# Attention stage of a five-stage graph network: one output unit moved to the end of the unit list, the norm done in the buffer of x, a third buffer of folded rows

### What is the reference?

```python
def gat_layer(x, graph, W, b):
    h = x @ W
    s = jnp.einsum('bnd,bmd->bnm', h, h) * graph
    s = jnp.where(s == 0.0, NEG_INF, s)
    a = jax.nn.softmax(s, axis=2)
    return jnp.einsum('bnm,bmd->bnd', a, h) + b
heads = jax.vmap(lambda W, b: gat_layer(flow_x, graph, W, b))(Wh, bh)
cat = jnp.moveaxis(heads, 0, 2).reshape(B, N, H * D)
x = jax.nn.leaky_relu(cat, negative_slope=0.01)
out = gat_layer(x, graph, W_out, b_out)
L1 = jax.nn.leaky_relu(out, negative_slope=0.01)
...
x = _layernorm(x + L1, axis=-1)
```

### Which lines change?

The list of units loses the empty place, and the output unit of sample 5 moves from behind head 3 of sample 6 to the place behind (7,7): the list now ends with (7,7), output 5, output 6, output 7. For this the folded rows have three buffers instead of two. The residual, the centring and the scaling are written into `x_rows` instead of `y`, the squares into `h_rows` instead of a buffer of their own, and the output is stored from `x_rows`. The waits follow: `x_rows` is loaded again when its store has landed, `y` is written again once the residual before has read it, and `h_rows` is written after the squares were reduced and squared into after its store has landed. The last three stores stand at the end. For (7,7) alone ScalarE makes the negative part (`fall`) and GpSimd adds the part to the folded rows (`gather`) one or two tiles earlier. In GpSimd's program the residual of one output unit now stands behind the last steps of the norm of the unit before.

```diff
--- before.py
+++ after.py
@@ -984,7 +984,7 @@
         x_fold = [sb(f"g_x_fold{k}", [P, HN]) for k in range(2)]
         x_value = [sb(f"g_x_value{k}", [P, BLOCKS, C]) for k in range(2)]
         h_rows = sb("g_h_rows", [P, 4, 2, C])
-        h_fold = [sb(f"g_h_fold{k}", [P, HN]) for k in range(2)]
+        h_fold = [sb(f"g_h_fold{k}", [P, HN]) for k in range(3)]
         h_value = sb("g_h_value", [P, BLOCKS, C])
         query = [sb(f"g_query{k}", [P, N]) for k in range(2)]
         tile = [sb(f"g_tile{k}", [P, N]) for k in range(SLOTS)]
@@ -997,7 +997,7 @@
         below = sb("g_below", [P, NT, GROUPS, ROWS])
         part = sb("g_part", [P, HN])
         y = sb("g_y", [P, 4, 2, C])
-        sq = sb("g_sq", [P, 4, 2, C])
+        sq = h_rows
         mean = sb("g_mean", [P, NT])
         var = sb("g_var", [P, NT])
         rstd = sb("g_rstd", [P, NT])
@@ -1010,15 +1010,15 @@
         for b in range(BATCH):
             for h in range(HEADS):
                 units.append((b, h))
-                if h == 3 and 1 <= b < BATCH - 1:
+                if h == 3 and 1 <= b < BATCH - 2:
                     units.append((b - 1, "out"))
+        units.append((BATCH - 3, "out"))
         units.append((BATCH - 2, "out"))
-        units.append(None)
         units.append((BATCH - 1, "out"))
         LAST = len(units) - 1
 
         def real(u):
-            return 0 <= u <= LAST and units[u] is not None
+            return 0 <= u <= LAST
 
         def index(u):
             return sum(1 for w in range(u) if real(w))
@@ -1040,10 +1040,10 @@
 
         def at_once(u):
 
-            return is_head(u) and not real(u + 2)
+            return is_head(u) and u == place(BATCH - 1, HEADS - 1)
 
         def later(u):
-            return is_head(u) and real(u + 2)
+            return is_head(u) and not at_once(u)
 
         def joins(u):
             return sum(1 for w in range(u) if later(w))
@@ -1060,7 +1060,7 @@
 
         def score_rhs(u):
             b, h = units[u]
-            return h_fold[b % 2] if h == "out" else x_fold[b % 2]
+            return h_fold[b % 3] if h == "out" else x_fold[b % 2]
 
         def value(u):
             b, h = units[u]
@@ -1086,6 +1086,11 @@
                     for g in range(GROUPS):
                         sp.dma_start(x_value[b % 2][g * ROWS:(g + 1) * ROWS, :, :],
                                      x_in[b].rearrange("(m p) c -> p m c", p=ROWS)).then_inc(e["g_v_loaded"], 16)
+
+                def store_out(b):
+                    sp.wait_ge(e["g_norm"], 7 * (b + 1))
+                    for f in range(2):
+                        sp.dma_start(x_out[b].rearrange("(f j p) c -> f p j c", f=2, p=P)[f], x_rows[b % 3][:, :, f, :]).then_inc(e["g_stored"], 16)
 
                 for k in range(2):
                     half = slice(k * C, (k + 1) * C)
@@ -1109,7 +1114,7 @@
                         if b >= 2:
                             sp.wait_ge(e["g_mixed"], index(place(b - 2, HEADS - 1)) + 1)
                         if b >= 3:
-                            sp.wait_ge(e["g_norm"], 7 * (b - 2))
+                            sp.wait_ge(e["g_stored"], 32 * (b - 2))
                         load_x(b)
 
                     sp.wait_ge(e["g_hT_copied"], b)
@@ -1121,13 +1126,10 @@
                     for g in range(GROUPS):
                         sp.dma_start(h_value[g * ROWS:(g + 1) * ROWS, :, :],
                                      h_dram[b - 1].rearrange("(m p) c -> p m c", p=ROWS)).then_inc(e["g_h_loaded"], 16)
-                    if b >= 2:
-                        sp.wait_ge(e["g_norm"], 7 * (b - 1))
-                        for f in range(2):
-                            sp.dma_start(x_out[b - 2].rearrange("(f j p) c -> f p j c", f=2, p=P)[f], y[:, :, f, :]).then_inc(e["g_stored"], 16)
-                sp.wait_ge(e["g_norm"], 7 * BATCH)
-                for f in range(2):
-                    sp.dma_start(x_out[BATCH - 1].rearrange("(f j p) c -> f p j c", f=2, p=P)[f], y[:, :, f, :]).then_inc(e["g_stored"], 16)
+                    if 2 <= b <= BATCH - 2:
+                        store_out(b - 2)
+                for b in range(BATCH - 3, BATCH):
+                    store_out(b)
                 sp.wait_ge(e["g_stored"], 32 * BATCH)
 
             @block.tensor
@@ -1202,7 +1204,7 @@
                 def turn_hidden(b):
                     pe.wait_ge(e["g_hidden"], HEADS * (b + 1))
                     for j in range(4):
-                        mm = nc.tensor.transpose(ps_m[:, BANK_X, j * P:(j + 1) * P], h_fold[b % 2][:, j * P:(j + 1) * P], ident[:, :])
+                        mm = nc.tensor.transpose(ps_m[:, BANK_X, j * P:(j + 1) * P], h_fold[b % 3][:, j * P:(j + 1) * P], ident[:, :])
                     mm.then_inc(e["g_hT_ready"], 1)
 
                 def out_rows(u):
@@ -1364,7 +1366,7 @@
                         if i == 0 and is_head(u - 2):
                             add_bias(u - 2, 0)
                             add_bias(u - 2, 1)
-                        if i == 1 and is_head(u - 2):
+                        if i == (0 if at_once(u - 2) else 1) and is_head(u - 2):
                             fall(u - 2, 0)
                             fall(u - 2, 1)
                         if i == 1:
@@ -1385,12 +1387,14 @@
                                 act.wait_ge(e["g_hT_ready"], b + 1)
                                 if b >= 1:
                                     act.wait_ge(e["g_h_stored"], 32 * b)
+                                if outs(u - 3) >= 1:
+                                    act.wait_ge(e["g_reduced"], 2 * outs(u - 3))
                                 nc.scalar.activation(h_rows[:, :, :, :].rearrange("p j f c -> p (j f c)"), ps_m[:, BANK_X, :],
                                                      ACT.Copy).then_inc(e["g_hT_copied"], 1)
                             if is_out(u - 2):
                                 act.wait_ge(e["g_o_ready"], outs(u - 2) + 1)
                                 if outs(u - 2) >= 1:
-                                    act.wait_ge(e["g_stored"], 32 * outs(u - 2))
+                                    act.wait_ge(e["g_norm"], 7 * (outs(u - 2) - 1) + 1)
                                 nc.scalar.activation(y[:, :, :, :].rearrange("p j f c -> p (j f c)"), ps_m[:, BANK_X, :],
                                                      ACT.Copy).then_inc(e["g_o_copied"], 1)
 
@@ -1405,18 +1409,20 @@
 
                     o = outs(u)
                     b = units[u][0]
+                    rows = x_rows[b % 3][:, :, :, :]
                     if step == 0:
                         pool.wait_ge(e["g_o_leaky"], o + 1)
-                        ins = nc.gpsimd.tensor_tensor(y[:, :, :, :], y[:, :, :, :], x_rows[b % 3][:, :, :, :], ALU.add)
+                        ins = nc.gpsimd.tensor_tensor(rows, y[:, :, :, :], rows, ALU.add)
                     if step == 1:
                         pool.wait_ge(e["g_reduced"], 2 * o + 1)
                         ins = nc.gpsimd.tensor_scalar(mean[:, :], mean[:, :], 1.0 / C, None, ALU.mult)
                     if step == 2:
                         pool.wait_ge(e["g_norm"], NORM * o + 2)
-                        ins = nc.gpsimd.tensor_tensor(y[:, :, :, :], y[:, :, :, :], spread(mean), ALU.subtract)
+                        ins = nc.gpsimd.tensor_tensor(rows, rows, spread(mean), ALU.subtract)
                     if step == 3:
                         pool.wait_ge(e["g_norm"], NORM * o + 3)
-                        ins = nc.gpsimd.tensor_tensor(sq[:, :, :, :], y[:, :, :, :], y[:, :, :, :], ALU.mult)
+                        pool.wait_ge(e["g_h_stored"], 32 * sum(1 for at in HIDDEN_AT if at <= u + 3))
+                        ins = nc.gpsimd.tensor_tensor(sq[:, :, :, :], rows, rows, ALU.mult)
                     if step == 4:
                         pool.wait_ge(e["g_reduced"], 2 * o + 2)
                         ins = nc.gpsimd.tensor_scalar(var[:, :], var[:, :], 1.0 / C, EPS, ALU.mult, ALU.add)
@@ -1425,7 +1431,7 @@
                         ins = nc.gpsimd.tensor_tensor(rstd[:, :], var[:, :], minus_half[:, :], ALU.pow)
                     if step == 6:
                         pool.wait_ge(e["g_norm"], NORM * o + 6)
-                        ins = nc.gpsimd.tensor_tensor(y[:, :, :, :], y[:, :, :, :], spread(rstd), ALU.mult)
+                        ins = nc.gpsimd.tensor_tensor(rows, rows, spread(rstd), ALU.mult)
                     ins.then_inc(e["g_norm"], 1)
 
                 def invert(u, i):
@@ -1455,10 +1461,10 @@
                     b, h = units[u]
                     pool.wait_ge(e["g_part_copied"], heads(u) + 1)
                     if h == 0:
-                        nc.gpsimd.tensor_copy(h_fold[b % 2][:, :], part[:, :]).then_inc(e["g_hidden"], 1)
+                        nc.gpsimd.tensor_copy(h_fold[b % 3][:, :], part[:, :]).then_inc(e["g_hidden"], 1)
                     else:
                         pool.wait_ge(e["g_hidden"], heads(u))
```

(12 more changed lines are left out.)

### Where does the old version spend its time?

One profiled execution on the slowest core, in us unless ns is written; L12 is line 12 of the kernel. 1 busy time (PEld: TensorE's weight loads), 2 busy tenths in 40 slices (PEclk: granted clock), 3 DMA queues, 4 the chain that ended last, 5 costly groups with the idle time before them and its releaser, 6 DMA issues. The chain is left out here.

```text
span 3135.9 us, 66240 instructions
## 1 busy us (share of the span) xinstructions
PE 2674.5 (85%) x27523; PEld 1197.9 (38%) x27523; DVE 2441.0 (78%) x2722; ACT 1990.6 (63%) x2728; POOL 2014.2 (64%) x1480
## 2 busy tenths in 40 slices
PE   3877878878748999999999999999999759599997
PEld 2311212111123444444444444444444347374443
DVE  4699998988829899899998899988998511331998
ACT  1488887878727888888878878788788511120110
POOL 0489888888737788888878788787888523300000
PEclk6999999999878999999999999999999879789999
DMA  5000000000032002020020200202010130410000
GB/s 185 7 1 8 1 8 8 8 8 1 7 71 48 2 2 36 2 39 2 2 39 2 39 2 5 36 2 39 2 22 2 18 94 1 96 27 0 4 11 14
DMA packets 179988, 70.54 MB, mean 22 GB/s; under 512 B 165090, under 2 KB 174562, under 8 KB 179682
## 3 DMA queue, kind: packets, MB, share of 16 engines
q1 hardware_dynamic: 179682, 66.22, 10.1%
HBM read 51.52 MB, written 14.68 MB: 21 GB/s over the span
## 5 line engine op out<-in xcount | busy, mean ns | idle before, releaser
L1510 DVE CUSTOM_DVE_ANT_0 g_tile<-g_ps_s,g_fence 128x1024 f32<-128x1024 f32 x576 | 705.3, 1225 | 168.2 <-PE g_ps_s L1144 97.3
L1522 DVE STREAM_TRANSPOSE g_turned<-g_tile 128x1024 f32<-128x1024 f32 x576 | 714.3, 1240 | 2.0 <-POOL g_tile L1447 1.9
L1301 ACT ACTIVATE g_tile<-g_tile,g_least 128x1024 f32<-128x1024 f32 x576 | 658.6, 1145 | 76.7 <-DVE g_least L1510 76.7
L1447 POOL TENSOR_TENSOR g_tile<-g_tile,g_row_inv 128x1024 f32<-128x1024 f32 x360 | 682.6, 1896 | 28.2
L393 POOL TENSOR_TENSOR h_weighted<-h_elu,h_coef 128x1024 f32<-128x1024 f32 x256 | 605.9, 2373 | 117.5 <-DVE h_elu L928 106.1
L1144 PE MATMUL g_ps_s<-g_x_fold,g_query 64*128 64x512 f32 x2048 | 567.7, 639 | 11.3 <-DVE g_least L1510 10.2
L1176 PE MATMUL g_ps_m<-g_turned,g_x_value 32*64 32x256 f32 x16384 | 525.1, 383 | 22.1 <-issue 18.2
L1441 POOL TENSOR_TENSOR g_row_inv<-g_row_sum,g_minus_one 128x1 f32<-128x1 f32 x576 | 322.3, 560 | 290.4 <-ACT g_tile L1301 288.7
L1176 PEld LDWEIGHTS g_ps_m<-g_turned,g_x_value 32*64 32x64 f32 x16384 | 343.5, 131 | 305.9 <-issue 264.1
L594 PE MATMUL h_ps_c<-h_hT,h_pick 64*64 64x512 f32 x2048 | 292.2, 642 | 161.1 <-DVE h_shifted L910 160.9
L910 DVE SCALAR_TENSOR_TENSOR h_shifted<-h_ps_c,h_agg,h_beta 128x1024 f32<-128x1024 f32 x256 | 327.3, 1279 | 45.0 <-PE h_ps_c L594 36.9
(11 more groups left out here) (328 smaller groups left out, 3113.9 us busy)
## 6 DMA issues: line engine op xcount, KB each, us to landing
g_x_value<-x SPq DMA_DIRECT2D x32, 256.0 KB, 6.4
g_h_value<-g_hidden SPq DMA_DIRECT2D x32, 256.0 KB, 6.0
a_adj<-in_adj SPq DMA_DIRECT2D x8, 512.0 KB, 6.5
adjT<-a_adjT SPq DMA_DIRECT2D x8, 512.0 KB
h_adjT<-adjT SPq DMA_DIRECT2D x1, 4096.0 KB, 17.8
g_graph<-in_adj SPq DMA_DIRECT2D x8, 512.0 KB, 6.9
c_adjT<-adjT SPq DMA_DIRECT2D x1, 4096.0 KB, 13.0
k_adjT<-adjT SPq DMA_DIRECT2D x1, 4096.0 KB, 16.8
```

The costliest lines, as they stand in the source:

```text
L1301: nc.scalar.activation(tile[k][:, :], tile[k][:, :], ACT.Exp, bias=least[k][:, :], scale=-1.0, accum_out=row_sum[k][:, :]).then_inc(e["g_p ...
L1447: nc.gpsimd.tensor_tensor(tile[k][:, :], tile[k][:, :], row_inv[k][:, :].broadcast_to([P, N]), ALU.mult).then_inc(e["g_scaled_pool"], 1)
L1510: nc.vector.tensor_tensor_reduce(out=tile[k][:, :], in0=ps_s[n % 2][:, :], in1=fence[:, i, :], scale=1.0, scalar=-LOWEST, op0=ALU.add, op1 ...
L1522: nc.vector.transpose(turned[index(u) % 2][:, :, i, :], tile[n % SLOTS][:, :].rearrange("p (m n) -> p m n", n=ROWS)).then_inc(e["g_turned" ...
```

### How long did it take before?

| what | value |
|---|---|
| median of three runs | 3141.71 us |
| lowest and highest run | 3141.62, 3153.81 us |
| the profiled execution: its time, its span | 3137.64 us, 3135.9 us |
| granted TensorE clock, mean | 0.947 of full speed |
| PE busy (share of the span) | 2674.5 us (85%) |
| DVE busy | 2441.0 us (78%) |
| ACT busy | 1990.6 us (63%) |
| POOL busy | 2014.2 us (64%) |
| DVE L1510, the mask of the attention stage | 576 x 1225 ns, 705.3 us |
| DVE L1522, its transposes | 576 x 1240 ns, 714.3 us |

### What did the forecast say?

VectorE was taken to set the pace while the units run. The terms -22.3 + 1.5 + 5 + 4 - 1.5 = -13.3, with one microsecond for a fuller TensorE, gave about -12.5: 3129 us, 8 in 10 between 3122 and 3138.

### Faster or slower?

The kernel needs nearly the same time, 0.22% less.

| | before | after |
|---|---|---|
| median of 20 runs each | 3141.87 us | 3137.62 us |
| lowest to highest | 3134.83 to 3154.09 | 3130.35 to 3142.32 |
| ratio after / before, 95% interval | | 0.9978 [0.9968, 0.9988] |
| span of the profiled execution | 3135.9 us | 3138.1 us |
| first mask of the attention stage | 939.82 us | 949.16 us |

The change makes the kernel faster by 0.22%, by the ratio 6.9 us (3.8 to 10.1); the two medians are 4.25 us apart. The span of the one profiled execution says the opposite, and it has to be set aside: the lines of the page of the kernel after are nearly those of before,

What follows compares the result with a forecast made beforehand.

Steps and rivals of the forecast that it cites:

- The unit in the stream: Attention stream paced by VectorE: taking output 5 out removes about 22.3 us, from 191.55 us for nine units against 169.23 for eight.
- the filled place costs 1.5 us more than the empty one: From output 6's first mask to output 7's: 45 us instead of 43.5, as the last heads' chain competes with output 6's tiles.
- sample 7's values can be loaded only when output 6 has been mixed: At the end: the load takes 5.4 us to land, so the last mix starts some 5 us later.
- output 6's norm stands ahead of output 7's residual for 4 us: At the end: second half of output 6's norm, 1.68 us power, estimated 4 us with small neighbours, precedes output 7's residual.
- the filled place keeps the clock up and gives 1.5 us back: Last mix, 8.88 us: TensorE's clock sank to 0.77 in the gap; filling it may give back 1.5 us.
- output 7's tiles take one microsecond more beside a fuller TensorE: Beside output 7, near the end: one microsecond added to the sum for a fuller TensorE.
- The strongest way to be slower: Filled place overlaps nothing, TensorE waiting at the product as now: 43.5 us plus 21.1, +8 in all, 3150 us; slower 0.07.

### Why the direction was right and the gain half of the forecast

Forecast: 12.5 us faster, 3129 us in a range of 3122 to 3138, and most likely within half a per cent. Measured: 0.9978 [0.9968, 0.9988], that is 6.9 us faster; the median, 3137.62 us, is 0.4 us below the upper end of the range.

An output unit is a sample's ninth attention; the empty place is the `None` in the list, between output 6 and output 7; the last heads' chain is what must follow the last two heads before output 7 can be scored: projection, part, gather into the folded rows, product.

**The main cause.** Taking the sixth sample's output unit out of the stream saves 20.95 us in the traces, and putting it into the empty place gives 14.7 of them back: 5.3 in the filled place and 9.4 behind it. The empty place had not been idle time without a use. While it stood empty, the last heads' chain ran without rivals, and output 6 had freed its value buffer, its PSUM bank and GpSimd before output 7 needed them. With the place filled, output 6 takes 27.70 us instead of 21.11, the last mix starts 6.1 us behind its last transpose instead of at once, and output 6's norm puts 3.6 us between output 7's leaky ReLU and its residual. The 9.4 us behind the filled place are 6.0 for that mix and 3.6 for the norm, together with two pieces that nearly cancel, 2.6 us more for the last mix and rows and 2.9 less for output 7's tiles; a kernel with the old list and the rest of the change had both of these too. Each giveback shrank by an edit of its own: gathers ahead of tile 1, 2.55 us; a free buffer for the values, 3.3 us; the sum of squares first, 3.6 us; and the three together brought the ratio to the kernel before from 0.9978 to 0.9951 [0.9933, 0.9968].

**Step by step.**

- The unit in the stream was put at 22.3 us; it was worth 20.95. The 22.3 came from the difference between a stretch of nine units with an output and another of eight units. The nine hold the fold of the next sample's x, and the eight, which are the last sample's, have none: 169.23 us was too short a measure of eight units without an output. In the kernel after, sample 6 has no output among its heads, and its eight units take 170.5 us, with 21.4 and 22.2 where x is folded.
- That the filled place costs 1.5 us more than the empty one is the step that failed most among those that the move decides: it cost 5.3. Against a kernel with the old list and the rest of the change, whose empty place ran at a higher clock, it is 7.1. The chain was timed as one that competes for TensorE. With TensorE's wait at the product taken away (output 7's product made from another sample's fold) the unit still took 25.84 us instead of 27.70, since ScalarE's program stood 3.43 us at the last part, waiting for GpSimd, with exponentials behind it, and VectorE waited 2.64 us for a division that GpSimd had behind its gathers. The chain crosses the programs of three engines, and here it stalled the tiles that stood behind it in each of them. The Trainium skill, Perfetto Trace Analysis, section "Per-engine timelines", calls ScalarE, VectorE and GpSimd strictly first in, first out; the trace agrees, with the exponentials of ready tiles standing behind that 3.43 us wait.
- That sample 7's values can be loaded only when output 6 has been mixed, and that the last mix would start some 5 us later, held: it starts 6.1 us behind the last transpose, 6.0 later than before. But the load was only the last of two waits. With the load moved into a free buffer the mix still waited 2.8 us, for the rows of output 6 to leave the shared PSUM bank. The forecast did not see that second wait; it changes nothing in the sum, and it halves what removing the first is worth (3.3 us). On the load itself: its four parts of 256 KB are issued over 2.9 us and land 3.6 to 6.5 us behind their issues, and the mix started 8.3 us behind the first issue. The Trainium skill, DMA: Bandwidth & Descriptors, section "Anatomy of one DMA — SWDGE (gpsimd) path", puts a fixed cost of about 2.0 us on a DMA of GpSimd's path. The transfers here are issued by SyncE, and the stores of 128 KB in this window landed in 2.0 to 2.2 us in all.
- That output 6's norm stands ahead of output 7's residual for 4 us held: 4.4 us instead of 0.8, and 3.6 us came off with one swap in VectorE's program.
- That the filled place keeps the clock up and gives 1.5 us back failed. The granted clock over output 7's mix and rows was 0.87 of full speed in the trace before and 0.72 in the one after, and the two took 10.9 and 13.4 us. But this is not the move's doing either: with the old order and the rest of the change mix and rows took 9.59 and 3.68 us, and in the changed order they were back at 8.87 and 2.00 with the gathers ahead of tile 1, at 8.84 and 2.00 with all three edits. Quick and slow ends came with either order; whether it goes with the kernel or with the execution stays open, as each kernel was profiled once.
- That output 7's tiles take one microsecond more beside a fuller TensorE failed too: from its first mask to the end of its last transpose they took 28.5 us before and 25.6 after. Nor does this come from the move, as they took 25.6 us with the old list too. In the trace before, TensorE had half its clock for some microseconds in the middle of them, and in the one after the full clock.
- The strongest way to be slower, a full unit of 21.1 us on top of the empty place's 43.5, did not come: the two places together grew by 5.3 us, so 15.8 of the 21.1 overlapped.
- That the shared buffers (norm in `x_rows`, squares in `h_rows`) cost nothing was left unsaid in the sum, and holds to what the runs resolve: with the old order and all else of the change the ratio was 1.0002 [0.9987, 1.0017], and the units of the stream from output 5 on were the same to 0.1 us.

The sum of the forecast was -12.3 before rounding, that of the traces -6.2, and 6.1 lie between them: 1.35 in the stream, 3.8 in the place and 0.9 in the tail. The small error in the tail is luck. There the late mix cost 1.0 us more than forecast and the norm 0.4 less, but the clock at the end came out 4.1 us worse than forecast and output 7's tiles 3.9 us better, and these two cancel.

### What carries over to other kernels?

An idle place on the pacing engine is not free capacity until the programs of all engines have been read there: what fills it queues behind the chain that made it idle, and whatever follows it finds its buffers one unit later. At the end of a pipeline read, for the last unit, each wait in order (load, shared bank, transposes, then the norm of the one before), since taking away the last to arrive gives only the distance to the next. And compare two traces from marks inside the stage that was changed: here the spans of single executions differed by more, and the other way, than the change is worth.

### What did the runs show of the hardware that was not expected?

- The same 272 matmuls (last mix and rows) took 10.8 to 10.9 us in four of the eight profiled executions and 13.3 to 13.4 in the other four, in the old order and in the new. The four with the quick end had a stretch at half clock among output 7's tiles, which then took 26.8 to 28.8 us; the four with the slow end had the full clock there, and all took 25.6. Tiles, mix and rows together took 37.7 to 39.7 us in the first four and 38.9 to 39.1 in the others: most of what was won in one piece was lost in the other. In two stretches of 6 us of the trace after (columns: stretch, its length, busy us of PE, PEld, DVE, ACT and POOL, PEclk, DMA share, GB/s), the granted clock is about half and then full, that is at its levels of 1.2 and 2.4 GHz:

```profile
2498.00:2504.00 6.00, 5.84 (x120) 4.30 (x128) 0.69 (x1) 0.00 (x0) 4.95 (x6) 0.53 0.19 46
2504.00:2510.00 6.00, 4.66 (x154) 3.34 (x138) 0.00 (x0) 1.08 (x2) 0.09 (x1) 1.00 0.01 3
```

  TensorE had stood idle for 3.71 us before this mix. With the values in a free buffer it stood idle for only 0.78 us, and the mix was as slow, 9.97 us, so that long idle time is not what the slow mix needs. The Trainium skill, TensorE: Matmul & The Clock Gate, section "What's actually happening", names these two levels as the only ones; the windows here agree (0.53 is a mean over a window that is nearly all at the lower one).
- Stages that no edit touched moved the stage's first mask by up to 9.3 us between executions, and the units around an output unit are together up to 3 us longer at some samples than at others. A change of 7 us was seen with 20 runs and not with one.
